# Products of the identity into an unread PSUM bank around the transposes of every layer norm

**Profiler page.** The page is one execution under the profiler, slowest core; times in us unless marked ns, Lnnn a source line. Parts: engine busy times, 40 slices in busy tenths (PEclk is TensorE's granted clock), DMA queues, the critical chain, the costliest instruction groups (busy, mean ns, idle before and its releaser), DMA issues. The chain is left out here.

```text
span 1880.5 us, 32055 instructions
## 1 busy us (share of the span) xinstructions
PE 1713.0 (91%) x13456; PEld 1339.0 (71%) x13456; DVE 924.2 (49%) x1601; ACT 626.7 (33%) x950; POOL 295.8 (16%) x125
## 2 busy tenths in 40 slices
PE   6997789999985999999999999999977999995877
PEld 3446668888765787878888787878765777773555
DVE  3225563343433554546464655545544845524655
ACT  2224343332323253334344343525243312221232
POOL 0004022231202000000000000000001523323741
PEclk9998989999997999999999999999987999996788
DMA  9943033132115021211212130303003222215400
GB/s 351 370 154 101 18 124 131 67 112 89 67 49 146 1 71 37 69 39 54 54 36 71 28 80 18 89 1 96 16 2 108 95 85 74 68 35 158 145 16 23
DMA packets 82710, 157.40 MB, mean 84 GB/s; under 512 B 10113, under 2 KB 45569, under 8 KB 76946
## 3 DMA queue, kind: packets, MB, share of 16 engines
q1 hardware_dynamic: 82578, 155.49, 26.1%
HBM read 154.43 MB, written 1.05 MB: 83 GB/s over the span
## 5 line engine op out<-in xcount | busy, mean ns | idle before, releaser
L1546 PE MATMUL cross_ps_r<-cross_T_hi,kv_wk_hi 128*128 128x400 f32 (+1 forms) x512 | 185.3, 362 | 14.7 <-ACT cross_keys L1357 7.8
L1440 DVE CUSTOM_DVE_ANT_0 cross_pr<-cross_ps_s,cross_mask 128x400 f32<-128x400 f32 (+2 forms) x256 | 134.8, 571 | 92.3 <-PE cross_ps_s L1566 91.9
L1546 PE MATMUL cross_ps_r<-cross_T_lo,kv_wk_hi 128*128 128x400 f32 (+1 forms) x512 | 178.3, 348 | 0.0
L1546 PE MATMUL cross_ps_r<-cross_T_hi,kv_wk_lo 128*128 128x400 f32 (+1 forms) x512 | 178.0, 348 | 0.0
L1555 PE MATMUL cross_ps_r<-kv_wv_hi,cross_T_hi 128*128 128x512 f32 (+1 forms) x416 | 170.0, 409 | 0.0
L1555 PE MATMUL cross_ps_r<-kv_wv_hi,cross_T_lo 128*128 128x512 f32 (+1 forms) x416 | 163.9, 394 | 0.0
L1555 PE MATMUL cross_ps_r<-kv_wv_lo,cross_T_hi 128*128 128x512 f32 (+1 forms) x416 | 163.9, 394 | 0.0
L1357 ACT ACTIVATE cross_keys<-cross_ps_r,cross_bk 128x400 f32<-128x400 f32 (+1 forms) x128 | 76.0, 595 | 246.3 <-PE cross_ps_r L1546 246.3
L1376 ACT ACTIVATE cross_pT<-cross_ps_r 128x512 f32<-128x512 f32 (+1 forms) x192 | 92.3, 514 | 159.3 <-PE cross_ps_r L1578 158.6
L1430 DVE TENSOR_TENSOR cross_vals<-cross_ps_r,cross_bv 128x512 f32<-128x512 f32 (+1 forms) x104 | 71.6, 689 | 144.0 <-PE cross_ps_r L1555 141.4
L1578 PE MATMUL cross_ps_r<-all_ident,cross_pr 128*128 128x128 f32 (+1 forms) x832 | 120.2, 283 | 14.6 <-DVE cross_pr L1456 9.2
(11 more groups left out here) (257 smaller groups left out, 3321.7 us busy)
## 6 DMA issues: line engine op xcount, KB each, us to landing
moe_raw<-in_w SPq DMA_DIRECT2D x27, 1024.0 KB, 5.0
ctx_raw_T<-in_ctxT SPq DMA_DIRECT2D x24, 1024.0 KB, 14.2
kv_raw_T<-in_ctxT SPq DMA_DIRECT2D x48, 400.0 KB
ctx_rows_first<-in_ctxN SPq DMA_DIRECT2D x8, 1024.0 KB, 9.8
att_raw_v<-in_a_wv SPq DMA_DIRECT2D x8, 1024.0 KB, 6.3
att_raw_o<-in_a_wo SPq DMA_DIRECT2D x16, 512.0 KB, 4.3
kv_raw_T<-in_ctxT SPq DMA_DIRECT2D x16, 402.0 KB
cross_mask<-in_mask SPq DMA_DIRECT2D x16, 400.2 KB, 4.8
```

Source lines behind the costliest of these rows:

```text
L1440: dve.tensor_tensor_reduce(pr[:, h, cols], ps_s[:, h, 0:CHV[c]], neg[:, cols], 1.0, LOW, ALU.add, ALU.max, cmax[:, h, c:c + 1]).then_inc(m ...
L1546: mm = pe.matmul(ps_r[:, at, 0:CHW[c]], w, t, start=(k == 0 and n == 0), stop=(k == KT - 1 and n == 2))
```

**Timings so far.**

| what | before |
|---|---|
| median of 3 executions | 1886.22 us (1885.13 to 1886.64) |
| the profiled execution's own time | 1882.27 us |
| its span in the profile | 1880.5 us |
| mean granted clock of TensorE | 0.949 |
| PE busy | 1713.0 us, 91% |
| DVE busy | 924.2 us, 49% |
| ACT busy | 626.7 us, 33% |
| first norm: load of the identity | issued at 2.62 us, lands 4.3 us after |
| last product before / first transpose / first product of the stage, 2nd norm | 139.1 / 144.91 / 151.59 us |
| the same, 3rd norm | 229.9 / 235.67 / 241.96 us |
| the same, 4th norm | 555.4 / 561.2 / 569.57 us |
| the same, 6th norm | 1702.2 / 1711.38 / 1727.44 us |
| products of the stage spaced 0.43 us, 2nd, 3rd, 4th norm | until 156.0, 244.9, 572.6 us |
| VectorE's last subtraction in the 3rd norm | ends at 240.69 us |
| GpSimd's split of wq in the 4th norm | 564.24 to 568.75 us |

**Computes.**

```python
def _layernorm(x, axis=-1, eps=1e-05):
    m = jnp.mean(x, axis=axis, keepdims=True)
    v = jnp.var(x, axis=axis, keepdims=True)
    return (x - m) / jnp.sqrt(v + eps)

x = x + _L0_xattn_ref(_layernorm(x, axis=-1), ctx_1024)      # attention over 1601 rows
x = x + _L0_attn_ref(_layernorm(x, axis=-1), ...)            # 16 heads of 32
x = x + _L0_ffn_ref(_layernorm(x, axis=-1), ...)             # 8 experts and a shared one
x = x + _L1_xattn_ref(_layernorm(x, axis=-1), ctx_1024, ...) # 16 heads, mask and gain
x = x + _L1_attn_ref(_layernorm(x, axis=-1), ...)            # 16 heads, values of 256
x = x + _L1_ffn_ref(_layernorm(x, axis=-1), ...)             # 3 blocks of 4-bit weights
```

**Change tried.**

`keep_running` multiplies the identity (fp32, 128 x 128, 128 columns) into a PSUM bank that nothing reads. It runs 18 such products before the first wait on a normalised tile and 11 behind the last transpose. In the first norm the 18 come behind the wait for the identity's load. Nothing else changes.

```diff
@@ -31,6 +31,7 @@
 LOW = -3.0e38
+BEFORE_TURNS, BEHIND_TURNS = 18, 11
 CB, CW, TW = 3, 512, 66
@@ -87,6 +88,7 @@
         turned = m.pb("turned", [P, NT, KT, P])
+        unread = m.pb("unread", [P, 512])
@@ -137,13 +139,20 @@
         @block.tensor
         def _(pe):
+            def keep_running(n):
+
+                for i in range(n):
+                    pe.matmul(unread[:, 0:P], ident[:, :], ident[:, :], start=True, stop=True)
+
             if x_loaded is not None:
                 pe.wait_ge(x_loaded[NT], 16)
+            keep_running(BEFORE_TURNS)
             for t in range(NT):
                 pe.wait_ge(xn_ready, t + 1)
                 for k in range(KT):
                     turn = pe.transpose(turned[:, t, k, :], xn[:, t, k * P:(k + 1) * P], ident[:, :])
                 turn.then_inc(turned_ready, 1)
+            keep_running(BEHIND_TURNS)
```

**Estimate beforehand.** TensorE was taken to starve around norms and restart at 1.2 GHz. Norms one to six, +1, -2, -1, -0.7, -2.6 and 0, made -5.3 us together; predicted 1881 us, range 1877 to 1886.

**Effect.** The kernel needs nearly the same time, 0.2% less.

| what | before | with the change |
|---|---|---|
| median | 1884.85 us (12 executions, 1882.12 to 1887.24) | 1881.65 us (12 executions, 1877.56 to 1883.53) |
| ratio, 95% interval | | 0.998 (0.997 to 0.9989); the medians differ by 3.2 us |
| span of the profiled execution | 1880.5 us | 1881.4 us |
| mean granted clock | 0.949 | 0.961 |
| PE busy | 1713.0 us | 1742.7 us |

The two spans differ the other way than the medians. The executions of one kernel spread over 5 to 6 us. The profile of before is of a short one, that of after of a long one.

A forecast was written before the change was run, and what follows sets the result against it.

The forecast's parts named there:

- Price and fit of the products: At full clock 18 products take 3.9 us, fitting 4.1 us before the first transpose; the 11 behind take 2.4 us.
- Second norm: Stage behind the second norm: 4.4 us of slow products halve, 2.2 less 0.3 for the later block end, about -2 us.
- Third norm: Faster transposes end the block 0.6 us sooner, but the stage then waits for weight splits; about -1 us.
- Fourth norm: GpSimd's split holds the block's end until 568.75 us, so the gap stays and the clock may fall again; -0.7 us.
- Fifth norm: Stage behind the fifth norm: 5.9 us of slow work halve, less 0.3 for the later block end; -2.6 us.
- Sixth norm: Over 10 us idle remain for TensorE around the sixth norm; 0 us.
- First norm: Slow TensorE ends the 18 near 12.7 us; the stage starts 3 us later, waits on loads hide most; +1 us.
- The strongest way to slower: Clock falls anyway: 18 take 7.7 us, 11 take 4.7, four norms end some 6 us later, 1910 us; slower given 0.07.

**Why the predicted time came out and its parts did not.**

The main cause of the 3.2 us less: TensorE's clock is at 2.4 GHz when the stages behind the second and fifth norms begin, and it takes the 11 products behind the transposes to carry it there. With those 11 alone the kernel had a ratio of 0.9982 (0.9969 to 0.9996) to the kernel before, the whole change 0.998 (0.997 to 0.9989), and the 18 ahead alone 0.9995 (0.9982 to 1.0009). The last interval overlaps the other two; run side by side, the 11 alone took 1880.99 us and the 18 alone 1884.04 us, ten executions each. One product in every norm gave 1.0013, so the bank and the code are not it. In the fifth norm's stage the granted clock went from 0.50 to 1.00 and the first products from 0.43 to 0.23 us apart. In the second and fifth norms the 18 alone left the stage slow: 20.74 and 21.43 us from the norm's entry to the first scores, against 20.18 and 21.45 us before. With both it took 18.61 and 20.13 us.

The prediction was 1881 us, in a range of 1877 to 1886; measured were 1881.65 us. It summed to -5.3 us, and 3.2 us less were measured (2 to 6 us by the interval). Part of the match is luck: it counted from 1886.22 us, the median of three executions, and the kernel before took 1884.85 us in the twelve beside the change. The base was 1.4 us lower, and that made up for most of a gain 2.1 us smaller. Whether the kernel is faster by over 0.2% (given 0.57) or within 0.2% (given 0.36) the ratio does not decide. Point by point:

- Price and fit of the products, 3.9 us for 18 and 2.4 us for 11 at 2.4 GHz: right in kind, short by a tenth. They took 4.26 and 2.62 us. The 18 fitted: the first transpose began 4.09 us after the norm's entry, against 4.04 us before. The stages of norms 2 and 5 began 0.6 us later after the norm's entry than before (11.31 against 10.72 us in the second), where 0.3 was said.
- Second norm, said -2: measured -0.8 to -1.6 from its entry to its first scores (18.61 us, against 19.42 and 20.18 us in the kernels with one product and with none).
- Third norm, said -1, as its block ends 0.6 us sooner and the stage then waits for weight splits: the stage did begin 0.6 us sooner, and the logits came 1.2 us sooner after the entry, but half of that was waited away (26.96 against 27.53 us to the first hidden tile), and at the fourth norm's entry nothing is left (326.55 us after the third's, against 325.51 us before and 326.99 us with one product). Here the 11 are a cost: without them, with the 18 alone, the first hidden tile came after 26.30 us, and with the 11 alone after 29.67 us.
- Fourth norm, said -0.7 with the warning that the clock may fall again: it fell, and nothing was gained (25.93 us from its entry to the fourth query copy, against 25.02 us before and 26.18 us with one product). GpSimd's split held the block 3.59 us beyond the last of the 11. With 22 products there the gap was 1.25 us, and with the 11 behind slow transposes it was 1.60 us. In both the clock stayed at 1.00 and the stretch took 23.39 and 23.27 us. So it was the gap left open that lost this norm's gain.
- Fifth norm, said -2.6, the largest term: measured -1.3 (20.13 against 21.45 us). The slow products did halve, and with the block 0.6 us later the second of ScalarE's two copies of queries and keys began 2.1 us sooner. The step that failed is the one from there to the scores, which was put at nothing. The first copy reached VectorE at 1449.71 us while GpSimd split the value weights. VectorE's operation on it took 3.19 us and the next 0.68 us, against 0.7 us each before, so half a us was waited away. TensorE stood idle 2.03 us for them, the clock fell behind that, and the 64 products of the scores took 1.50 us and not 1.06: another 0.3 us.

The row of VectorE's wait, from the timeline of the kernel before and then of the changed one:

```profile
1449.22 4.56 POOL L626 TENSOR_TENSOR att_wv_lo<-att_raw_v,att_wv_hi 128x2048 fp32r<-128x2048 f32 x1 [5.56 <-ACT att_wv_hi L536]
...
1453.62 0.71 DVE L658 SCALAR_TENSOR_TENSOR att_qk<-att_qk 128x512 f32<-128x512 f32 x1 [7.15 <-ACT att_qk L551]
1456.49 0.69 DVE L658 SCALAR_TENSOR_TENSOR att_qk<-att_qk 128x512 f32<-128x512 f32 x1 [2.16 <-ACT att_qk L551]
1457.24 1.06 PE L798 MATMUL att_ps_r<-att_qk 32*64 32x64 f32 x64 [1.51 <-DVE att_qk L658]
```
```profile
1447.76 4.59 POOL L635 TENSOR_TENSOR att_wv_lo<-att_raw_v,att_wv_hi 128x2048 fp32r<-128x2048 f32 x1 [6.17 <-ACT att_wv_hi L545]
...
1449.71 3.79 DVE L667 SCALAR_TENSOR_TENSOR att_qk<-att_qk 128x512 f32<-128x512 f32 x2 [5.45 <-ACT att_qk L560]
...
1453.55 1.50 PE L807 MATMUL att_ps_r<-att_qk 32*64 32x64 f32 x64 [2.03 <-DVE att_qk L667]
```

The split runs from 1447.76 to 1452.35 us, and VectorE's first operation ends at 1452.90 us, 0.55 us behind it. Of the same two engines the Trainium skill (SBUF — State Buffer, section "SBUF: two separate sides") says that they share a port pair as an exclusive lock, held for the whole instruction. The trace agrees: an operation of 0.7 us, with two inputs in SBUF, lasted until GpSimd's was over.

- Sixth norm, said 0, as over 10 us idle remain: that TensorE has nothing to gain there held. That it costs nothing is open, and the traces speak against it. The issue of the norm's loads, at whose end the block ends, took 18.6 us before and 21.3 us after, and from the norm's entry to the end of the kernel it took 173.2 us before and 177.1 us after. In the three traces with 18 products ahead the loads took 20.5 to 21.3 us and the stretch to the end 173.9 to 177.1 us, in the five without them 18.6 to 19.9 us and 171.3 to 173.5 us. That is a link over eight traces; no run shows how the products would slow the loads.
- First norm, said +1: its transposes began at 12.4 us and its stage 3.4 us later than before, as said, and loads hid most. The third chunk's maximum came 0.7 us later, and the second norm began 0.5 us later. In eight traces the stretch between the two norms took 137.5 to 137.9 us where the clock did not fall in the first stage or fell near 33 us alone, 138.7 us where it fell twice, and 139.4 to 139.9 us where it fell near 50 us. Of the three with one fall near 33 us, the two with the products took 137.7 and 137.9 us and the one without 137.6 us. So this term is nearer to 0.2 us than to 1, and smaller than what chance does there.
- The strongest way to slower, a clock that falls all the same and 18 products of 7.7 us: nowhere in norms 2 to 5 of the changed kernel. It came in part in its first and sixth norm, 5.76 and 6.83 us, and in the second norm of two kernels with the same products there and none in the first, 5.88 us.

The terms of norms 2, 3 and 5, taken from the traces, sum to -2.5 to -3.5 us, near the 3.2 us measured. That they match this well is partly chance, as they leave out the fourth norm (-0.3 us against one product, +0.9 us against before) and the 2.7 us longer issue of loads in the sixth. With these, and against the kernel before, the sum is about nothing, as in the spans of the two traced executions (1880.5 and 1881.4 us). The clock also falls in places that the change does not touch. The value products of the second stage were slow at 162 us in three of the eight traces (14.1 to 14.3 us from scores to values, against 12.7 us in the other five), about 1.6 us for one such fall.

The Trainium skill (TensorE: Matmul & The Clock Gate, section "What's actually happening") says that the number of slow products at a kernel's start differs from run to run of one kernel. The traces show the like in mid-kernel: two kernels that are the same up to the fourth norm had the value products of the second stage slow in one (14.33 us) and fast in the other (12.69 us).

**What to carry to other kernels.**

Where TensorE idles ahead of a stage that it bounds, look at the granted clock at the stage's first products: what paid in the second and fifth norms was work that ran up to the stage's start. Work ahead of the wait paid by itself only in the third, where faster transposes let the stage begin 1.2 us sooner. Fit its length to the last engine of the block, as too little leaves the clock to fall (3.59 us open lost a norm's gain) and too much moves the start (0.6 us here). No kernel with fewer than 11 behind in norms 2, 3 and 5 was run, so whether fewer would do is open. And reckon the gain at the next consumer of the stage, not at TensorE: here 0.8 us of the largest term went into a wait behind GpSimd and the fall of the clock that followed.

**What the runs showed of the hardware beyond expectation.**

- The length of an idle gap alone did not decide whether the granted clock fell. With the 18 ahead alone it fell within 2.46 us idle between transposes and stage, in two norms, while 3.04 us idle in a third norm did not cost it at once. Behind a gap of 1.75 us at the entry of the second norm it fell in two of the five traces with 18 products there, and held in three. Gaps of 1.1 to 1.6 us between the last product of the fourth norm and its stage never cost it, in three traces.
- The clock came back from 16 transposes and the 11 products behind them, before the stage: with the 11 behind alone the low stretch of the second norm lasted from 146.3 to 153.2 us, and in the kernel before from 142.5 to 156.1 us.
- VectorE's four normalisations took 3.95 us in the fifth norm of the changed kernel, where GpSimd's 2.60 us split of the query weights fell among them. They took 1.92 us in the kernel with no products in norms 1 and 6 and 22 behind in norm 4, where that split began after them. Its stage began 9.29 us after the norm's entry and not 11.32, with the same products in that norm. That made up 2.0 of the 2.3 us by which it reached its first scores sooner, more than all products did in that norm. Timeline of the changed kernel:

```profile
1437.91 3.95 DVE L121 TENSOR_SCALAR last_xn<-all_x,ln_mv,ln_rstd 128x512 f32<-128x512 f32 x4
...
1438.99 2.60 POOL L507 TENSOR_TENSOR att_qk_lo<-att_raw_qk,att_qk_hi 128x1024 fp32r<-128x1024 f32 x1 [2.75 <-ACT att_qk_hi L503]
```

and of the other kernel:

```profile
1439.52 1.92 DVE L121 TENSOR_SCALAR last_xn<-all_x,ln_mv,ln_rstd 128x512 f32<-128x512 f32 x4
...
1441.37 2.38 POOL L507 TENSOR_TENSOR att_qk_lo<-att_raw_qk,att_qk_hi 128x1024 fp32r<-128x1024 f32 x1 [3.53 <-ACT att_qk_hi L503]
```
